# A mixture of experts in tiles of 128 rows, with every expert's weights resident in SBUF

## The diff under test

A tile has 128 rows in place of 256, which makes 39 tiles. All 8 experts' weights are loaded once, at the beginning of the mixture, and stay; the expert of a tile is chosen by a number read into a register. VectorE copies the first matrix of a tile to one of two fixed places (`w1_here`), and TensorE reads the second matrix (and VectorE the second bias) at an address from the register. The first bias of every tile is picked out beforehand on VectorE (`chosen`, `b1_terms`, `b1_here`). The fetch of rows now waits for `noted` instead of `out_moved`.

```diff
-ROWS = 256
+ROWS = 128
...
-        weights = sb("weights", [P, W_RING, PACK])
+        weights = sb("weights", [P, E, PACK])
...
-            sp.wait_ge(routed, 2)
-            for n in range(W_RING - 1):
-                fetch_weights(n, n)
+            for e in range(E):
+                sp.dma_start(weights[:, e, :], k.a["mlp"][e]).then_inc(w_loaded, 16)
...
             def go_up(n, s):
-                pe.wait_ge(w_loaded[s], 16 * ((n - s) // STEP) + 16)
+                pe.wait_ge(w1_copied, n + 1)
...
-                                     w1_of(weights[:, s], c), feat[:, s % 2, :], start=True, stop=True)
+                                     w1_of(w1_here[:, s % 2], c), feat[:, s % 2, :], start=True, stop=True)
...
-                                         w2_of(weights[:, s], c), start=(c == 0), stop=(c == FC - 1))
+                                         w2_of(expert_pack(e), c), start=(c == 0), stop=(c == FC - 1))
...
+                held[s] = expert_of(n)
                 go_up(n, s)
                 if not isinstance(n, int) or n >= 1:
-                    go_down(n - 1, (s - 1) % STEP)
+                    go_down(n - 1, (s - 1) % STEP, held[s - 1] if s else expert_of(n - 1))
...
-                                   bias=b1_of(weights[:, s], c)).then_inc(gelu, 1)
+                                   bias=b1_here[:, bass.ds(n, 1), c]).then_inc(gelu, 1)
...
             dve.sem_inc(routed, 2)
+
+            link(dve.tensor_scalar(expert[:], n_past[:], float(E - 1), None, ALU.min))
+            link(dve.tensor_tensor(chosen[:], bcast_free(expert[:], E),
+                                   k.slot_marks[:, 0:E].unsqueeze(1).to_broadcast([P, SLOTS, E]), ALU.is_equal))
+            dve.wait_ge(b1_loaded, 16)
+            for c in range(FC):
+                dve.tensor_tensor(b1_terms[:, :, c, :], chosen[:],
+                                  b1_all[:, :, c].unsqueeze(1).to_broadcast([P, SLOTS, E]),
+                                  ALU.mult).then_inc(b1_ready, 1)
+            dve.wait_ge(b1_ready, FC)
+            dve.tensor_reduce(b1_here[:], b1_terms[:], AX.X, ALU.add).then_inc(b1_ready, 1)
             dve.wait_ge(res_ready, 1)
...
             def move_feat(n, s):
-                dve.wait_ge(turned, n + 1)
+                held[s] = expert_of(n)
                 if not isinstance(n, int) or n >= 2:
                     dve.wait_ge(up, FC // 2 * (n - 1))
+                dve.tensor_copy(w1_here[:, s % 2], expert_pack(held[s])[:, 0:FFN]).then_inc(w1_copied, 1)
+                dve.wait_ge(turned, n + 1)
                 if not isinstance(n, int) or n >= W_RING:
                     dve.wait_ge(out_stored[s], 16 * R * ((n - s) // STEP))
                 dve.tensor_copy(row_token[:, s, :], rows_in[:, s, :, D].bitcast(U32)).then_inc(noted, 1)
...
-                    move_out(n - 1, (s - 1) % STEP)
+                    move_out(n - 1, (s - 1) % STEP, held[s - 1] if s >= 2 else expert_of(n - 1))
```

More of the change, by code:

```diff
@@ L99, in __init__ @@
         self.row_marks = sb("row_marks", [P, TOKENS // ROWS])
-        self.slot_marks = sb("slot_marks", [1, SLOTS])
+        self.slot_marks = sb("slot_marks", [P, SLOTS])
         def dram(name, shape, dt):
@@ L1135, in mixture @@
         upto = sb("upto", [P, E, E])
-        n_past = sb("n_past", [1, SLOTS])
-        past = sb("past", [1, SLOTS, E])
+        n_past = sb("n_past", [P, SLOTS])
+        past = sb("past", [P, SLOTS, E])
+        expert = sb("expert", [P, SLOTS])
+        chosen = sb("chosen", [P, SLOTS, E])
+        b1_all = sb("b1_all", [P, E, FC])
+        b1_terms = sb("b1_terms", [P, SLOTS, FC, E])
+        b1_here = sb("b1_here", [P, SLOTS, FC])
+        w1_here = sb("w1_here", [P, 2, FFN])
         tile_expert = sb("tile_expert", [1, SLOTS], I32)
@@ L1156, in mixture @@
             "turned", "moved", "up", "gelu", "down", "out_moved", "summed", "halved"))
-        w_loaded, rows_loaded, out_stored = ([sem(f"{n}{i}") for i in range(W_RING)]
-                                             for n in ("w_loaded", "rows_loaded", "out_stored"))
+        rows_loaded, out_stored = ([sem(f"{n}{i}") for i in range(W_RING)]
+                                   for n in ("rows_loaded", "out_stored"))
+        w_loaded, b1_loaded, b1_ready, w1_copied = map(sem, (
+            "w_loaded", "b1_loaded", "b1_ready", "w1_copied"))
         result_stored, numbered, noted, sending, weighed, pool_summed = map(sem, (
@@ L1166, in w1_of, with expert_pack @@
             return pack[:, c * P:(c + 1) * P]
+        def expert_pack(e):
+            return weights[:, bass.ds(e, 1), :].rearrange("p e f -> p (e f)")
         def w2_of(pack, c):
@@ L1197, in _ @@
         def _(sp):
[L1198 to L1201, removed]
             def fetch_rows(n, s):
@@ L1205, in fetch_rows @@
                     "(p r) d -> p r d", r=R)).then_inc(rows_loaded[s], 16)
-            sp.wait_ge(routed, 2)
-            for n in range(W_RING - 1):
-                fetch_weights(n, n)
+            sp.dma_start(b1_all[:], k.a["mlp"][0:E, :, B1_AT:B1_AT + FC].rearrange("e p c -> p e c")
+                         ).then_inc(b1_loaded, 16)
+            for e in range(E):
+                sp.dma_start(weights[:, e, :], k.a["mlp"][e]).then_inc(w_loaded, 16)
             sp.wait_ge(scattered, 16 * TILES)
@@ L1217, in one @@
                 if not isinstance(n, int) or n >= 1:
-                    sp.wait_ge(out_moved, n)
+                    sp.wait_ge(noted, n)
                 if not isinstance(n, int) or n + W_RING - 1 < SLOTS:
                     fetch_rows(n + W_RING - 1, before)
-                    fetch_weights(n + W_RING - 1, before)
             over_slots(sp, one, 0)
@@ L1291, in turn, with expert_of @@
                 last.then_inc(turned, 1)
+            def expert_of(n):
+                return pe.value_load(tile_expert[0:1, bass.ds(n, 1)], min_val=0, max_val=E - 1)
             def go_up(n, s):
-                pe.wait_ge(w_loaded[s], 16 * ((n - s) // STEP) + 16)
+                pe.wait_ge(w1_copied, n + 1)
                 pe.wait_ge(moved, n + 1)
@@ L1302, in go_up, with go_down @@
                     last = pe.matmul(ps_h[:, at // 2, at % 2 * ROWS:(at % 2 + 1) * ROWS],
-                                     w1_of(weights[:, s], c), feat[:, s % 2, :], start=True, stop=True)
+                                     w1_of(w1_here[:, s % 2], c), feat[:, s % 2, :], start=True, stop=True)
                     if c % 2 == 1:
                         last.then_inc(up, 1)
-            def go_down(n, s):
+            def go_down(n, s, e):
                 pe.wait_ge(gelu, FC * n + FC)
@@ L1322, in one @@
                     turn(n + 1, (s + 1) % STEP)
+                held[s] = expert_of(n)
                 go_up(n, s)
                 if not isinstance(n, int) or n >= 1:
-                    go_down(n - 1, (s - 1) % STEP)
+                    go_down(n - 1, (s - 1) % STEP, held[s - 1] if s else expert_of(n - 1))
+            held = {}
             pe.wait_ge(routed, 3)
             turn(0, 0)
+            pe.wait_ge(w_loaded, 16 * E)
             over_slots(pe, one, 0)
-            go_down(SLOTS - 1, (SLOTS - 1) % STEP)
+            go_down(SLOTS - 1, (SLOTS - 1) % STEP, held[(SLOTS - 1) % STEP])
         @block.scalar
@@ L1356, in one @@
                                    ps_h[:, at // 2, at % 2 * ROWS:(at % 2 + 1) * ROWS], ACT.Gelu,
-                                   bias=b1_of(weights[:, s], c)).then_inc(gelu, 1)
+                                   bias=b1_here[:, bass.ds(n, 1), c]).then_inc(gelu, 1)
+            act.wait_ge(b1_ready, FC + 1)
             over_slots(act, one, 0)
@@ L1418, in _ @@
             link(dve.tensor_reduce(ends[:], upto[:], AX.X, ALU.add))
-            link(dve.tensor_tensor(past[:], ends[0:1, :].unsqueeze(1).to_broadcast([1, SLOTS, E]),
+            link(dve.tensor_tensor(past[:], ends[:].unsqueeze(1).to_broadcast([P, SLOTS, E]),
                                    bcast_free(k.slot_marks[:], E), ALU.is_le))
             link(dve.tensor_reduce(n_past[:], past[:], AX.X, ALU.add))
-            dve.tensor_scalar(tile_expert[:], n_past[:], float(E - 1), None, ALU.min).then_inc(routed, 1)
+            dve.tensor_scalar(tile_expert[:], n_past[0:1, :], float(E - 1), None, ALU.min).then_inc(routed, 1)
             link(dve.tensor_tensor(ends[:], ends[:], n_tiles[:], ALU.subtract))
@@ L1456, in _, with expert_of @@
             over_batches(dve, add_res)
+            def expert_of(n):
+                return dve.value_load(tile_expert[0:1, bass.ds(n, 1)], min_val=0, max_val=E - 1)
             def move_feat(n, s):
-                dve.wait_ge(turned, n + 1)
+                held[s] = expert_of(n)
                 if not isinstance(n, int) or n >= 2:
                     dve.wait_ge(up, FC // 2 * (n - 1))
+                dve.tensor_copy(w1_here[:, s % 2], expert_pack(held[s])[:, 0:FFN]).then_inc(w1_copied, 1)
+                dve.wait_ge(turned, n + 1)
```

(16 more changed lines are left out.)

## The computation

```
probs = softmax(xt @ gate_w);  gate_val, expert_idx = max, argmax(probs)
he = gelu(xe @ W1[e] + b1[e])          # 128 -> 512, for the tokens of expert e
ye = he @ W2[e] + b2[e]                # 512 -> 128
moe_out = ye * gate_val
rm = gelu(xt @ rW1 + rb1) @ rW2 + rb2
ff = moe_out * coef[0] + rm * coef[1]
```

## Baseline

| what | us |
|---|---|
| median of 3 runs | 1712.51 (1710.81 to 1714.0) |
| the profiled execution's own time | 1707.79 |
| its span in the profile | 1706.0 |
| TensorE busy in the span | 1439.1 (84%) |
| VectorE busy | 1305.2 (77%) |
| ScalarE busy | 1147.8 (67%) |
| GpSimd busy | 604.7 (35%) |

### One profiled run, no edit

The page is one execution under the profiler, slowest core; times in us unless marked ns, Lnnn a source line. Parts: engine busy times, 40 slices in busy tenths (PEclk is TensorE's granted clock), DMA queues, the critical chain, the costliest instruction groups (busy, mean ns, idle before and its releaser), DMA issues. The chain is left out here.

```text
span 1706.0 us, 32559 instructions
## 1 busy us (share of the span) xinstructions
PE 1439.1 (84%) x12048; PEld 630.3 (37%) x12048; DVE 1305.2 (77%) x1950; ACT 1147.8 (67%) x1651; POOL 604.7 (35%) x913
## 2 busy tenths in 40 slices
PE   2579999999899947389999999457999999989994
PEld 1312222222768934112222223321222222276893
DVE  7499999997653237899999996749999999765323
ACT  5648988988343414368898987565888898834341
POOL 5533233332154544422333331253223323215453
PEclk9869999999699977779999999686999999969997
DMA  8622222221024731522222211062222221102475
GB/s 233 220 75 57 73 73 72 72 56 23 1 78 140 214 109 64 177 77 59 72 70 69 74 49 23 1 221 74 58 73 73 72 71 55 23 1 79 134 215 162
DMA packets 102456, 151.07 MB, mean 89 GB/s; under 512 B 23471, under 2 KB 71871, under 8 KB 101558
## 3 DMA queue, kind: packets, MB, share of 16 engines
q1 hardware_dynamic: 91178, 139.45, 26.6%
q0 software_dynamic: 11136, 9.72, 1.9%
HBM read 98.41 MB, written 51.26 MB: 88 GB/s over the span
## 5 line engine op out<-in xcount | busy, mean ns | idle before, releaser
L979 DVE TENSOR_REDUCE maxes<-f_att_ring 128x2 f32<-128x1024 f32 x512 | 605.8, 1220 | 32.2 <-PE f_att_ring L867 10.4
L1022 ACT ACTIVATE f_att_probs<-f_att_ring 128x1024 f32<-128x1024 f32 x512 | 518.4, 1025 | 59.7 <-PE f_att_ring L888 51.9
L908 PE MATMUL f_psl<-f_att_probs,v 128*9 128x256 f32 x4096 | 317.6, 383 | 3.4 <-DVE f_att_inverse L969 3.2
L979 DVE TENSOR_REDUCE maxes<-a_att_ring 128x2 f32<-128x1024 f32 x256 | 303.0, 1220 | 15.9 <-PE a_att_ring L867 4.9
L1022 ACT ACTIVATE a_att_probs<-a_att_ring 128x1024 f32<-128x1024 f32 x256 | 259.5, 1025 | 31.7 <-PE a_att_ring L888 27.8
L867 PE MATMUL f_att_ring<-k_stack,q_stack 48*128 48x512 bf16 x1024 | 206.2, 403 | 70.3 <-DMA k_stack<-k_dram 39.0
L888 PE MATMUL f_att_ring<-q_stack,k_stack 51*128 51x512 bf16 x1024 | 201.8, 391 | 1.9 <-DVE maxes L979 1.9
L908 PE MATMUL a_att_ps_o<-a_att_probs,v 128*9 128x256 f32 x2048 | 160.2, 386 | 1.7 <-DVE a_att_inverse L969 1.6
L1355 ACT ACTIVATE f_moe_hidden<-f_moe_psh,f_moe_weights 128x256 f32<-128x256 f32 x184 | 76.9, 471 | 111.5 <-PE f_moe_psh L1302 110.7
L867 PE MATMUL a_att_ring<-k_stack,q_stack 48*128 48x512 bf16 x512 | 103.3, 404 | 36.3 <-DMA k_stack<-k_dram 20.7
L1512 POOL DMA_INDIRECT done_dram<-f_moe_rows_out,f_moe_row_token x92 | 90.4, 983 | 104.6 <-DVE f_moe_rows_out L1474 90.6
(11 more groups left out here) (202 smaller groups left out, 1880.4 us busy)
## 6 DMA issues: line engine op xcount, KB each, us to landing
f_moe_weights<-in_mlp SPq DMA_DIRECT2D x46, 578.0 KB
q_stack<-q_dram SPq DMA_DIRECT2D x96, 96.0 KB
k_stack<-k_dram SPq DMA_DIRECT2D x96, 96.0 KB
v<-v_dram SPq DMA_DIRECT2D x24, 288.0 KB, 6.6
q_dram<-f_proj_part SPq DMA_DIRECT2D x16, 384.0 KB, 3.6
k_dram<-f_proj_part SPq DMA_DIRECT2D x16, 384.0 KB, 5.1
q_stack<-q_dram SPq DMA_DIRECT2D x96, 64.0 KB
k_stack<-k_dram SPq DMA_DIRECT2D x96, 64.0 KB
```

What stands on the lines that cost most here:

```text
L908: last = pe.matmul(ps_o[32 * g:32 * g + VW, j % 2, q], v_sb[b % 2][:, kt, 4 * j + g, :], probs[:, (8 * j + 2 * kt + g // 2) % PROBS, g % 2 ...
L979: dve.tensor_reduce(by_pair[:, quarter, :, c], ring_slot("queries", r * UNITS + w), AX.X, ALU.max).then_inc(q_maxed, 1)
L1022: act.activation(probs[:, v % PROBS], ring_slot("keys", b * UNITS + v), ACT.Exp, scale=SCALE).then_inc(exp_done, 1)
```

## A guess before measuring

The ring's trip, not TensorE, was taken to bound the expert stage: 39 tiles at 2.5 us against 85.8, +11.7; +8.6 after savings at the end; with 1.5 for bias selection, two mixtures about +20, so 1732 us, range 1704 to 1756.

## Measured

New time over old: 1.0067, so slower.

The changed kernel takes 1723.38 us (median; 1721.3 to 1723.62) against 1711.66 us of the kernel before in the same rounds: ratio 1.0067, 95% interval 1.0053 to 1.008. It is slower by about 11.5 us. The two profiled executions have spans of 1719.5 and 1706.0 us, 13.5 apart.

What follows compares the result with a forecast made beforehand.

Steps and rivals of the forecast that it cites:

- TensorE's half price: Expert stage: a tile of 128 rows needs about 1.87 us of TensorE against 3.73 for 256, 12.9 less per mixture.
- A ring doesn't shrink with the tile: Expert stage: VectorE notes tile n+4's tokens only once tile n's rows are stored, so TensorE's gain isn't expected.
- The trip: Expert stage, move-out to note: 5.85 us with two stores, 4.56 with one, about 0.13 less for a shorter move-out.
- The shape of the loop: Expert stage, VectorE's order: tile n+4's note precedes tile n+2's move-out, so two tiles last one trip, 4.8 us.
- the ring's limit: Expert stage: one trip with note and features takes 4.8 us for two tiles, 2.4 each.
- the forecast's rival: Expert stage: stores land sooner without weight traffic, 2.0 us a tile, kernel near 1694; chance of faster by over 0.2%: 0.16.
- The register reads: Expert stage: VectorE reads an expert number between features and move-out in half the rounds; 2.5 us a tile, not 2.4.
- The bias selection: Ahead of the residual additions on VectorE: some 4.6 us of work, of which 1.5 is let through in each mixture.
- The end: Last tile of each mixture: one store saved (1.3 us) and half a tile of filling (1.8), turning +11.7 into +8.6.
- The sum: Each mixture: +11.7 us for the stage, +8.6 with fill and end; two mixtures with bias selection about +20, 1732 us.

## Looking back

### Why the prediction came out right, and which of its terms did not

The main cause of the measured outcome: a tile of 128 rows, which TensorE can do in 1.87 us, took 2.35 us, where 2.13 would have kept the time from the first to the last move-out. It is held up by reading the tile's expert number into registers and addressing by it, on TensorE and on VectorE, and by the trip of a result to DRAM that a ring of four tiles has to wait for. With the reads gone from both engines, a tile took 2.13 us, and the stretches from first to last move-out 80.8 and 81.1 us, as before the change (81.3 and 80.8): the ring's wait alone uses up what the half tiles save, and the reads on top make the stage longer. The kernel then took 1705.4 us, against 1712.65 of the kernel before on that chip. With rings of eight as well a tile took 1.87 us and the kernel 1685.3.

- **TensorE's half price.** The prediction gave a tile of half the rows half the time, 1.87 us. With rings of eight and no reads a tile took 1.87 us. Right.
- **A ring doesn't shrink with the tile.** The prediction had the note of tile n+4 wait for the store of tile n. Right as a mechanism: without register reads, VectorE waited for a landing store 33 times in the second mixture, and eight slots in place of four then took the kernel from 1705.4 to 1685.3 us. In the changed kernel itself the wait stood only once in four tiles, because the reads filled the time; rings of eight with the reads kept brought the kernel to 1714.99 us (1.0008 of before).
- **The trip, mis-sized.** The time from a move-out to the note that waits for its store was put at 4.43 us; it measured 3.72. Counted from the start of the store's issue by GpSimd, the landing took 3.2 us before (the second store of a tile, from 1603.35 to the note at 1606.59) and 2.6 after. Around it the DMA engines moved 188 GB/s before and 48 after; the weights no longer stream. That this is the reason was not tried by itself; the store of before also stood behind another, issued 1.29 us ahead. The Trainium skill, "DMA: Bandwidth & Descriptors", section "Latency and other measured facts", says that a lighter load of the memory makes a DMA's fixed cost smaller; the trace agrees in direction.
- **The shape of the loop.** The prediction closed it over two tiles in VectorE's order. In the trace without reads the chain closed over three, with a first and a second group of TensorE in it: 6.54 us, 2.18 for a tile. This error is small: with the measured trip and its own 0.4 us for note and features, the forecast's loop gives (3.72 + 0.4) / 2 = 2.06; in that trace it took 4.13 us for two tiles (move-outs at 1630.26 and 1634.39), and the mean spacing was 2.13. The oversized trip put the ring's limit at 2.4; as it measured, the ring alone leaves the expert stage as long as before. So the store did land sooner, as the forecast's rival had it (without weight traffic, a tile of 2.0 us and a faster kernel), but the ring still held a tile at 2.13.
- **The register reads, mis-sized the other way.** They had 0.1 us of a tile, and only on VectorE. They cost 2.35 - 2.13 = 0.22 with rings of four, and 2.19 - 1.87 = 0.32 with eight. TensorE's were left out without a reason: each takes 301 + 151 + 18 ns in its queue, and gaps of 0.30 to 0.47 us stand between its transpose and its first group.
- **One engine's reads are no cure.** Gone from TensorE alone, the kernel took 1714.25 us (1.0024 of before); gone from VectorE alone, 1720.78 (1.0054). The chain through the other engine is nearly as long.
- **The bias selection.** It was let through with 1.5 us in each mixture and cost none in the first: from routing to the first move-out 68.0 us before and after, though VectorE spent 4.7 us more there. Its residual additions caught up while TensorE worked on. In the second mixture this stretch became 2.5 us shorter.
- **The end.** For the last tile's single store and the shorter fill, 3.1 us of each mixture were expected; from the last move-out to the first addition of a fetched result it was 10.8 and 10.3 us before and 8.8 and 8.7 after, so 2.0 and 1.6 us came off there, and the fill of the second mixture is in the 2.5.
- **The sum.** +11.7 for each stage was forecast, with fill and end +8.6; the stages measured +8.3 and +8.6 between their first and last move-outs. The total of 1732 was about 9 us too high: 3.4 and 3.1 of it from the two stages and 3 from the bias selection.

So the ring named in the forecast is one of the two limits, but not enough for a slower kernel; the reads had to come on top. The size came out near because two errors largely cancelled, and that was luck: the ring's limit was put too high, and the reads were priced too low.

### What to carry to other kernels

When a tile is cut in half, list what doesn't halve: the time to store and land a result, a register read in an engine's queue, a turn of the loop. Divide each loop through a ring by the number of tiles that really fit into it, with every engine's work on the way, and compare with the engine's pace. If two such limits lie close together, taking away one shows little; take away both before a cause is called small.

### What was not expected of the hardware

- A register read is long beside the work of a tile: 301 ns for the load and 470 with its arithmetic and assertion in TensorE's queue, against 0.99 us for a first group of eight matmul records; in VectorE's queue the load took 305 ns and its arithmetic 190.
- At a turn of the loop the move-outs stood 3.1 us apart in place of 2.0 to 2.3, once in four tiles with a body of four and once in eight with a body of eight. Without register reads and with rings of eight the spacing was 1.9 us nearly everywhere, with one of 2.06 in eight. With the reads gone from TensorE alone the longest regular spacing was 2.6 to 2.7 us, and with them gone from VectorE alone it stayed at 3.1. What it is in TensorE's reads that makes the turn dear was not separated.
- A store of 128 rows of 512 bytes landed 2.4 to 2.6 us after GpSimd began to issue it.
